# A four-layer graph network: weaving the last edge layer with the last layer's table, and two smaller moves

## The edit

The order of the dense items interleaves the chunks of the last edge layer with those of the table, two chunks apart; each chunk is normalised by itself. In the neighbour layer's pair loop the source matmuls follow each batch of eight columns, not each group of sixteen. The neighbour layer's normalisation and scaling move to ScalarE.

```diff
@@ dense_items
-    for l in range(5):
-        out += [(f"edge{l}", c, w, "act" if l < 4 else "dve") for c, w in CHUNKS]
-    out += [("last", c, w, "act") for c, w in CHUNKS]
+    for l in range(4):
+        out += [(f"edge{l}", c, w, "act") for c, w in CHUNKS]
+    for m, (c, w) in enumerate(CHUNKS):
+        out.append(("edge4", c, w, "dve"))
+        if m >= LAG:
+            out.append(("last", *CHUNKS[m - LAG], "act"))
+    out += [("last", c, w, "act") for c, w in CHUNKS[-LAG:]]
...
@@ vector
-            norm(X)
-            link(tt(T[:, :, :], X[:, :, :], wide(deg[:, DIS2, :], P), ALU.mult))
-            v.sem_inc(x_ready, 1)
+            deviations()
+            link(v.scalar_tensor_tensor(out=sd[:, 1, :], in0=mv[:, :, 0], scalar=-1.0, in1=sd[:, 0, :],
+                                        op0=ALU.mult, op1=ALU.mult))
+            v.sem_inc(scales_ready, 1)
...
-            take("edge4", DIS2)
-            norm(X)
-            v.sem_inc(x_ready, 1)
+            for m, (c, w) in enumerate(CHUNKS):
+                take("edge4", DIS2, final[m])
+                v.wait_ge(dve_done, n[0])
+                link(ts(root[:, 0, 0:w], mv[:, c:c + w, 1], EPS, None, ALU.add))
+                v.sem_inc(root_asked, 1)
+                roots[0] += 1
+                v.wait_ge(root_done, roots[0])
+                link(v.reciprocal(sd[:, 0, c:c + w], root[:, 1, 0:w]))
+                for j in range(c, c + w):
+                    ins = ts(X[:, j, :], X[:, j, :], mv[:, j, 0:1], sd[:, 0, j:j + 1], ALU.subtract, ALU.mult)
+                link(ins)
+                v.sem_inc(x_ready, 1)
...
@@ scalar
+            act.wait_ge(scales_ready, 1)
+            for j in range(NT):
+                act.activation(X[:, j, :], X[:, j, :], ACT.Identity, scale=sd[:, 0, j:j + 1],
+                               bias=sd[:, 1, j:j + 1]).then_inc(x_scaled, 1)
+                if j:
+                    act.wait_ge(x_scaled, j)
+                    act.activation(T[:, j - 1, :], X[:, j - 1, :], ACT.Copy, scale=deg[:, DIS2, j - 1:j])
+            act.wait_ge(x_scaled, NT)
+            act.activation(T[:, NT - 1, :], X[:, NT - 1, :], ACT.Copy, scale=deg[:, DIS2, NT - 1:NT]).then_inc(x_ready, 1)
...
-            stage("edge4")
-            root_of()
-            stage("last")
+            asked = 0
+            for k in last_layer:
+                if items[k][0] == "last" and place[k] == asked:
+                    root_of()
+                    asked += 1
+                move(k)
+                if k > last_layer[0] and items[k - 1][0] == "last":
+                    take(k - 1)
+                if items[k][0] == "edge4" and place[k] == asked + 1:
+                    root_of()
+                    asked += 1
+            take(NI - 1)
...
@@ tensor, pair_groups
+                turns = 2 * n_g - 3
+
+                def sources(g, b):
+                    s = 2 * g + b - 1
+                    if not follow or not 0 <= s < turns:
+                        return
+                    if s == 0:
+                        neigh_start(q - 1, 1 - par)
+                    upto = -(-NT * (s + 1) // turns)
+                    ins = neigh(1 - par, 2, range(-(-NT * s // turns), upto))
+                    if upto == NT:
+                        ins.then_inc(p_ready, 1)
+
                 for g in range(n_g):
-                    group(g % 2, q * (P // CB) + (2 * g + 1), q * (P // CG) + (g + 1), (1, 2, 3))
-                    if follow and g < n_g - 1:
-                        if g == 0:
-                            neigh_start(q - 1, 1 - par)
-                        upto = -(-NT * (g + 1) // (n_g - 1))
-                        ins = neigh(1 - par, 2, range(done, upto))
-                        done = upto
-                        if upto == NT:
-                            ins.then_inc(p_ready, 1)
+                    group(g % 2, q * (P // CB) + (2 * g + 1), q * (P // CG) + (g + 1), (1, 2, 3), lambda b: sources(g, b))
...
@@ tensor, last edge layer
-            pe.wait_ge(x_ready, 3)
+            pe.wait_ge(*z_taken(k0 + item_count["neigh"] - 1))
...
-            for l in range(5):
+            for l in range(4):
...
-            product(owed)
-            pe.wait_ge(x_ready, 4)
-            stage("last", lambda k: turn(k, X))
+            for k in last_layer:
+                if items[k][0] == "edge4":
+                    spread(k, owed=owed if k == last_layer[0] else None)
+                else:
+                    pe.wait_ge(x_ready, 4 + place[k])
+                    turn(k, X)
+                if k > last_layer[0]:
+                    product(k - 1)
+            product(NI - 1)
```

More of the change, by code:

```diff
@@ L60 @@
 CHUNKS = [(c, min(CH, NT - c)) for c in range(0, NT, CH)]
+LAG = 2
 GROUPS = [slice(a, b) for a, b in ((0, 1), (1, 3), (3, 7), (7, 13), (13, 19), (19, NT))]
@@ L284, in quick_program @@
         t3_ready = sem("t3_ready")
+        scales_ready = sem("scales_ready")
+        x_scaled = sem("x_scaled")
         x_ready = sem("x_ready")
@@ L321, in quick_program @@
             item_count[it[0]] = place[-1] + 1
-        slot = [(k - first_item["edge0"] if it[0].startswith("edge") else place[k]) % 2 for k, it in enumerate(items)]
+        slot = [(k - first_item["edge0"] if k >= first_item["edge0"] else place[k]) % 2 for k, it in enumerate(items)]
+        last_layer = list(range(first_item["edge4"], NI))
+        number = {it[:2]: k for k, it in enumerate(items)}
+        final = [number["edge4", c] for c, _ in CHUNKS]
+        table_items = [number["last", c] for c, _ in CHUNKS]
         def z_taken(k):
@@ L477, in _ @@
                 sp.dma_start(EWB[t * EK:(t + 1) * EK, t, :], a["L3_gnn_edge_w"]).then_inc(ewb_zero, 16)
-            for k in range(first_item["last"], NI):
+            for k in table_items:
                 c, w = items[k][1:3]
@@ L748, in take @@
             def take(st, scale, tiles=None):
-                for k in range(first_item[st], first_item[st] + item_count[st]):
-                    if tiles is not None and k != tiles:
-                        continue
+                for k in range(first_item[st], first_item[st] + item_count[st]) if tiles is None else [tiles]:
                     c, w = items[k][1:3]
@@ L804, in _, with deviations @@
             roots = [3]
-            def norm(out_t):
+            def deviations():
                 v.wait_ge(dve_done, n[0])
@@ L812, in norm @@
                 link(v.reciprocal(sd[:, 0, :], root[:, 1, 0:NT]))
+            def norm(out_t):
+                deviations()
                 for j in range(NT):
@@ L1400, in _, with group @@
             pe.wait_ge(turn_taken, 10)
-            def group(g, b0, first, parts):
+            def group(g, b0, first, parts, between=None):
                 pe.wait_ge(grp_free, first)
@@ L1416, in group @@
                     ins.then_inc(hot_used, 1)
+                    if between:
+                        between(b)
             def pair_batch(r, hot_k, k):
@@ L1463, in pair_groups @@
             def pair_groups(q, par, follow, n_g=P // CG):
-                done = 0
-                for g in range(n_g):
-                    group(g % 2, q * (P // CB) + (2 * g + 1), q * (P // CG) + (g + 1), (1, 2, 3))
-                    if follow and g < n_g - 1:
-                        if g == 0:
-                            neigh_start(q - 1, 1 - par)
-                        upto = -(-NT * (g + 1) // (n_g - 1))
-                        ins = neigh(1 - par, 2, range(done, upto))
-                        done = upto
-                        if upto == NT:
-                            ins.then_inc(p_ready, 1)
+                turns = 2 * n_g - 3
[9 more added lines that the diff above has]
+                        ins.then_inc(p_ready, 1)
+                for g in range(n_g):
+                    group(g % 2, q * (P // CB) + (2 * g + 1), q * (P // CG) + (g + 1), (1, 2, 3), lambda b: sources(g, b))
                 if follow:
```

## The computation

```python
x = layernorm(x + gcn2(x))                  # encoder, two graph convolutions
x = layernorm(x + x @ W_self.T + b + (A_weighted @ x) / deg @ W_neigh.T)      # the neighbour layer
h = x                                       # five edge layers, edge attributes folded in
for l in range(5):
    h = norm_adj @ (h @ W[l] + edge_attr @ We[l].T + be[l]) + b[l]   # relu but for the last
x = layernorm(x + h)
xw = x @ W3                                 # the table of the last layer
out = layernorm(x + segment_sum(xw[src] * (edge_attr @ W3e), dst) + b3)
```

## The kernel as it stood

| | before |
|---|---|
| time, median of 3 (us) | 2942.41 (2932.23 to 2950.32) |
| the profiled execution: time / span (us) | 2945.71 / 2943.5 |
| mean granted TensorE clock | 0.75 |
| busy: PE, PEld, DVE, ACT, POOL | 80%, 61%, 45%, 23%, 28% |
| chain that ended last: PE, POOL, issue, DVE | 42%, 24%, 16%, 12% |

### Its profile

One profiled execution on the slowest core, in us unless ns is written; L12 is line 12 of the kernel. 1 busy time (PEld: TensorE's weight loads), 2 busy tenths in 40 slices (PEclk: granted clock), 3 DMA queues, 4 the chain that ended last, 5 costly groups with the idle time before them and its releaser, 6 DMA issues.

```text
span 2943.5 us, 59089 instructions
## 1 busy us (share of the span) xinstructions
PE 2365.1 (80%) x23439; PEld 1792.3 (61%) x23439; DVE 1311.1 (45%) x2540; ACT 662.4 (23%) x1499; POOL 810.0 (28%) x837
## 2 busy tenths in 40 slices
PE   4598898878777778999999999577777767775674
PEld 3588444457676778745545455566667667675563
DVE  8998457878888879700001011322222222222224
ACT  2355570036776750001111110100000000000000
POOL 3000000000000000000000000477777777777772
PEclk9555899967888888999999999555555565557755
DMA  5100004540000001100000000222222222222221
GB/s 153 33 0 0 15 8 144 175 54 3 4 4 4 4 7 52 37 1 1 1 1 1 1 1 1 61 58 57 58 59 57 58 59 59 57 59 57 57 59 41
DMA packets 102288, 114.61 MB, mean 39 GB/s; under 512 B 39632, under 2 KB 73589, under 8 KB 101847
## 3 DMA queue, kind: packets, MB, share of 16 engines
q0 software_dynamic: 27456, 57.92, 7.3%
q1 hardware_dynamic: 74650, 53.94, 6.9%
HBM read 106.17 MB, written 8.09 MB: 39 GB/s over the span
## 4 chain that ended last, share of the span: by engine, by line
PE 42%; POOL 24%; issue 16%; DVE 12%; DMA 2%; SPq 1%; DVEq 1%; another core or an unknown queue 0%; ACT 0%; POOLq 0%; ACTq 0%
POOL quick_big L514 24%; PE quick_ps L1354 23%; PE quick_ps L1508 4%; DVE quick_hot_high L868 3%; PE quick_ps L1423 3%; PE quick_ps L1413 3%; PE quick_ps L1305 3%; PE quick_ps L1445 2%; PE quick_ps L1312 2%; SPq L365 1%; DVE quick_hot_high L712 1%; DVE quick_hot_high L696 1%; DMA quick_big<-quick_low 1%; DVE quick_X L814 1%; PE quick_ps L1307 1%
## 5 line engine op out<-in xcount | busy, mean ns | idle before, releaser
L514 POOL DMA_INDIRECT quick_big<-quick_table,quick_idx x808 | 783.3, 969 | 2039.3 <-DVE quick_idx L961 1793.4
L1546 PE MATMUL quick_ps<-quick_big 128*128 128x128 f32 x1616 | 401.9, 427 | 292.3 <-DVE quick_big L973 256.4
L1546 PEld LDWEIGHTS quick_ps<-quick_big 128*128 128x128 f32 x1616 | 344.1, 315 | 350.1 <-DVE quick_big L973 284.5
L1354 PE MATMUL quick_ps<-quick_A,quick_T 128*128 128x512 fp8e4 (+1 forms) x2625 | 536.8, 361 | 15.5 <-DVE quick_T L740 15.5
L1354 PEld LDWEIGHTS quick_ps<-quick_A,quick_T 128*128 128x128 bf16 x2625 | 225.2, 99 | 269.4 <-issue 39.3
L1552 PEld LDWEIGHTS quick_ps<-quick_big 128*128 128x128 f32 x1616 | 345.7, 324 | 0.0
L1552 PE MATMUL quick_ps<-quick_big 128*128 128x76 f32 x1616 | 344.9, 405 | 0.0
L969 DVE COPY quick_idx<-quick_src_e 128x8 int32 (+1 forms) x98 | 16.9, 172 | 577.2 <-DMA quick_big<-quick_table,quick_idx 577.2
L1226 ACT COPY quick_big<-quick_ps 128x128 f32<-128x128 f32 x101 | 26.9, 266 | 1004.8 <-PE quick_ps L1540 1004.8
L973 DVE TENSOR_TENSOR quick_big<-quick_big,quick_ps 128x512 f32<-128x512 f32 x202 | 139.0, 688 | 234.7 <-PE quick_ps L1546 216.0
L1413 PE MATMUL quick_ps<-quick_hot_high,quick_hot_low 64*128 64x25 bf16 x9600 | 155.0, 173 | 103.5 <-DVE quick_hot_high L868 88.9
(11 more groups left out here) (193 smaller groups left out, 2361.7 us busy)
## 6 DMA issues: line engine op xcount, KB each, us to landing
quick_big<-quick_low SPq DMA_DIRECT2D x101, 256.0 KB, 3.8
quick_big<-quick_table,quick_idx POOLq DMA_INDIRECT x808
quick_big<-in_edge_attr_dram SPq DMA_DIRECT2D x200, 64.0 KB, 1.7
quick_wlist<-quick_big SPq DMA_DIRECT2D x1, 2080.0 KB, 7.5
quick_T<-quick_wlist SPq DMA_DIRECT2D x1, 2080.0 KB, 14.3
quick_table<-quick_T SPq DMA_DIRECT2D x6, 256.0 KB, 2.3
out_dram<-quick_X SPq DMA_DIRECT2D x1, 1536.0 KB
quick_dis_e<-in_c_base_dram SPq DMA_DIRECT2D x1, 404.0 KB
```

Of the source, the lines that this page charges most:

```text
L514: pool.indirect_dma_start(out=out_of(r, t), out_offset=None, in_=table[:, :], in_offset=bass.IndirectOffsetOnAxis(ap=idx[:, r, t:t + 1], a ...
L1354: ins = mm(p_bank(k)[:, 0:wide_n], parts[:, j, part, :], A8[:, j, c * P:c * P + wide_n], start=(j == 0 and part == 0), stop=(j == NT - 1 a ...
L1546: ins = mm(ps[:, 7, t * P:(t + 1) * P], ea_t[:, r, :], EWB[:, 4 * h + t, :], start=True, stop=True)
```

## Timing with the edit

Faster: a run takes 1.0% less time than it did.

| | before | after |
|---|---|---|
| time, median of 8 runs each (us) | 2948.63 (2932.23 to 2959.57) | 2917.29 (2909.40 to 2928.09) |
| ratio, 95% interval | | 0.9899 [0.9873, 0.9925] |
| the profiled execution: span (us) | 2943.5 | 2915.5 |
| mean granted TensorE clock | 0.75 | 0.77 |

The kernel became 31 us faster. The two profiled spans differ by 28.0 us, and cutting both timelines at the same events shows where. Each row starts where the row above ends.

What follows compares the result with a forecast made beforehand. The prediction took three places of one chain, where TensorE, VectorE or the first gather wait, as the bound. Gains of 11 (neighbour layer's end), 11 (tail) and 9 us (pair loop) sum to 31 us: 2911 us, range 2890 to 2930.

Steps and rivals of the forecast that it cites:

- The sum: Whole kernel: gains of 11, 11 and 9 us at three places of one chain, 31 us, so 2911 us.
- The end of the neighbour layer, 11 us: TensorE's 11.99 us idle behind VectorE's normalisation and multiply: ScalarE takes these over, 10 us off the path plus 1 us clock.
- for a TensorE clock that falls for a shorter time: End of the neighbour layer: an extra 1 us gained through the clock, beside 10 us off the path.
- The tail, 11 us: Last aggregation to first gather, 30.7 us: 11 us remain, 9 us of products and turns go before that aggregation; gain 11 us.
- The pair loop, 9 us: Neighbour layer's pair loop: source blocks of 8 save VectorE a quarter of its 36.4 us of waits, about 9 us.
- even spacing: Pair loop: evenly spaced source matmuls should save VectorE a quarter of its waits, about 9 us; TensorE's own gaps remain.
- The way to be slower: Pair loop: source block delays each group's second batch; 0.2 us on some 180 batches, 36 us less 22, gives 2956 us.

## Looking back

### Why the prediction was right or wrong

The main cause of the measured 31 us (2948.6 to 2917.3) is not one step but three of like size, each shown by a run of its own. Source matmuls in blocks of 8 instead of 16 gave 8.4 us alone (2936.7 against 2945.1), and the whole change without them was 10.5 us slower than with them (2927.8 against 2917.3; 12.8 us if each is taken from the kernel before of its own series). Weaving the last edge layer with the table, alone, gave 8.1 us (2937.0). The neighbour layer's normalisation on ScalarE alone gave 6.1 us in time and 9.6 us on the path in the trace (2939.0). The three runs of single parts sum to 22.6 us, and the difference to 31 lies within their intervals (each about plus or minus 5 us).

**The sum.** The prediction added 11 us for the end of the neighbour layer, 11 us for the tail (the way from the last aggregation to the first gather) and 9 us for the pair loop, 31 us in all, and came to 2911 us; the time was 2917.3 us. The saving is as forecast, but that it is met so closely is partly luck, as the terms below missed in both directions. The level is 6 us higher, because the kernel before, measured again, was at 2948.6 and not at 2942.4 us.

**The end of the neighbour layer, 11 us: right in its mechanism, 1 us too large.** VectorE's normalisation and multiply left the path and the gap shrank from 21.7 to 12.1 us. The step that failed is the extra 1 us "for a TensorE clock that falls for a shorter time": the attribute units took 108.6 us after 108.9, so the clock gave next to nothing.

**The tail, 11 us: mis-sized.** The gain on the path was 6.8 us in the trace of the whole change and 7.4 us in that of the weave alone. The work moved ahead of the last aggregation cost 10.7 us, not 9. What stays behind it took 13.3 us, not 11. The chain of root, normalise and turn had to be run for the chunk before the last one as well (its normalisation starts 2.0 us after the end of that aggregation), and in the profiled execution the last wait was for the store of the table, 3.8 us long, which the prediction had left out. In the run of the weave alone the bias add came last and the same stretch took 12.7 us, so the store accounts for some 0.6 us only.

**The pair loop, 9 us: near in its size, in part by luck, and only half right in its reason.** VectorE's wait for TensorE to have used the one-hot matrices fell from 50.7 to 37.0 us, by 27% (a quarter was forecast). But the prediction took its quarter of 36.4 us, the waits in a window that holds 129 of the 200 batches; of all 50.7 us it is 12.7 us, against 13.7 in the trace and 8.4 in the run of this part alone. (133.0 us by 915 is also 145 ns and not 146, which changes no block length.) Nor is it "even spacing" as such that did it. Blocks of 16 put between the two batches of a group, evenly spaced as well, took 2937.1 us, 20 us more than the whole change. It is that a block at half clock (3.78 us for 16, 2.08 us for 8) outlasts VectorE's 1.84 us for a batch by so much less. The prediction's 2.3 and 1.2 us for a block were means over both clocks. Part of the gain it did not see either: with blocks of 16 the clock fell a second time within a pair in up to four pairs of a trace, with a wait of VectorE of up to 2.1 us, and with blocks of 8 in none. And what the prediction did not see at all is that cutting blocks has a price in the clock: with blocks of 4 the granted clock stayed at 0.50 through nearly all of the loop and the kernel took 3086 us.

**The way to be slower** had a block delay the second batch of each group by 0.2 us. Such a delay exists at the start of a pair (0.76 and 0.85 us in one pair of the trace), but it replaces one of 2.46 us.

### What to carry to other kernels

When one engine fills two buffers and another empties them between blocks of other work, compare the longest such block, at the clock it really gets, with the time of one fill: what exceeds it is a wait. Here cutting the block helped only as long as the clock still rose, so look at the granted clock of the stretch after each cut. When work is woven into a stage to shorten a tail, count what is put ahead of the last step as well: here 10.7 of the 17.4 us taken out of the tail came back there.

### What the runs showed of the hardware

In the pair loop with source matmuls in blocks of 4, TensorE's clock stayed at its lower level for nearly the whole loop while the engine was busy 91 us of every 100, alternating 24 matmuls of 25 columns on 64 rows with 4 of 128 columns in f32 (granted clock 0.50, three windows of 100 us). With 48 and 8 of the same two kinds, in the whole change, it rose: in the pair looked at, the third source block, 5.5 us behind the first, ran at nearly the full rate (1.16 us instead of 2.08). With 96 and 16, in the kernel before, the second block did, 5.1 us behind the first (2.17 us instead of 3.78).

The Trainium skill's page "TensorE: Matmul & The Clock Gate" (Part 1: The HAM clock gate) says that "the default state is throttled, and activity releases the throttle". The trace agrees for the blocks of 8 and 16. For the blocks of 4 the measurement differs, if the profile's busy time is read as activity: the clock stayed low, and the measurement decides. What it is about the alternation that holds the clock down was not tried.
